# The order of the stages within one step of a software pipeline, reversed on every engine

### What does this kernel compute?

```python
edge_index = jnp.stack([src, dst])
x = layernorm(x + L0(x, edge_index, W, b))              # SAGE: mean of neighbours, matmul, relu, row norm
x = layernorm(x + L1(x, edge_attr_64, W, A, src, dst))  # attention over edges, segment softmax
x = layernorm(x + L2(x, edge_index, edge_weight, ...))  # two blocks: layer norm, GCN, relu, residual; then a matmul
x = layernorm(x + L3(x, edge_index, W1, ..., W2, ...))  # two GAT layers with four heads, elu after each
return x

# inside: gather, scale, sum by destination
msg = h[src] * norm[:, None]
out = jax.ops.segment_sum(msg, col, num_segments=n)
```

### Which lines change?

`in_turn` goes through each engine's list from its end, so that within a step the stages with the smallest lag come first. The stages, their lags, their waits and their buffers are the same, and so is the set of stages in each step. Generators still run after the plain stages of the step, their turns in the reversed order too.

```diff
     def step(i, r):
         running = []
-        for lag, kind, f in stages:
+        for lag, kind, f in reversed(stages):
             if (r - lag) % 2 == kind and (not isinstance(i, int) or 0 <= i * SL + r - lag < NG):
                 running.append(f(Turn(i, r - lag)))
```

### Where does the old version spend its time?

How to read it: one execution, slowest core, us unless ns; L and a number is a source line. 1 busy time by engine, 2 the same in 40 slices (tenths; PEclk the granted TensorE clock), 3 DMA queues, 4 the chain that set the end, 5 groups by cost and what they waited for, 6 DMA issues and landing times. The chain is left out here.

```text
span 7314.0 us, 109133 instructions
## 1 busy us (share of the span) xinstructions
PE 4829.6 (66%) x24742; PEld 3946.8 (54%) x24742; DVE 4695.4 (64%) x16823; ACT 3394.9 (46%) x6840; POOL 3323.9 (45%) x3190
## 2 busy tenths in 40 slices
PE   3840006999960999989999999995099980222222
PEld 3310004777750888878888788885088880122221
DVE  5860005989931599978888666661299940777776
ACT  0000004888810377755555333340055520599998
POOL 0077776777565222222221222217443347466665
PEclk5555557999955799999999999995599975555555
DMA  2000003666530466667777555543076640355554
GB/s 56 1 2 1 1 1 111 192 188 187 162 106 2 131 225 221 219 207 242 238 244 231 193 183 182 182 152 95 9 220 208 206 162 3 126 183 182 182 181 139
DMA packets 639919, 1052.05 MB, mean 144 GB/s; under 512 B 207401, under 2 KB 216443, under 8 KB 635166
## 3 DMA queue, kind: packets, MB, share of 16 engines
q1 hardware_dynamic: 506078, 786.06, 31.8%
q0 software_dynamic: 133312, 261.08, 13.1%
HBM read 627.49 MB, written 420.63 MB: 143 GB/s over the span
## 5 line engine op out<-in xcount | busy, mean ns | idle before, releaser
L2291 PE MATMUL pg<-rows,hot 128*128 128x256 f32 x792 | 368.1, 561 | 739.6 <-DVE ag L2381 712.9
L931 POOL DMA_INDIRECT rows<-t_p,srcpos x396 | 420.6, 1062 | 544.0 <-PE pg L2292 315.0
L2291 PEld LDWEIGHTS pg<-rows,hot 128*128 128x128 f32 x792 | 166.1, 261 | 750.1 <-issue 718.7
L1101 ACT ACTIVATE aT<-pa 128x512 f32<-128x512 f32 x99 | 58.6, 592 | 1073.9 <-PE pa L1066 1073.9
L1066 PE MATMUL pa<-hot,rows 128*128 128x128 f32 x792 | 106.8, 279 | 680.2 <-DMA rows<-in_x_dram,src 680.2
L931 POOL DMA_INDIRECT rows<-t_xz,srcpos x198 | 197.9, 1000 | 680.3 <-PE pa L1815 547.0
L931 POOL DMA_INDIRECT rows<-t_z,srcpos x198 | 200.7, 1014 | 670.8 <-PE pa L2044 528.7
L1280 POOL DMA_INDIRECT got<-t_scores,srcpos x396 | 423.3, 1069 | 126.3 <-issue 126.3
L1066 PEld LDWEIGHTS pa<-hot,rows 128*128 128x128 f32 x792 | 106.5, 196 | 686.0 <-DMA rows<-in_x_dram,src 680.6
L931 POOL DMA_INDIRECT rows<-t_x,srcpos x198 | 197.7, 998 | 557.5 <-PE pa L1557 398.8
L2400 DVE SCALAR_TENSOR_TENSOR v<-ex,above 128x512 f32<-128x512 f32 x396 | 272.3, 688 | 246.3 <-ACT above L2327 243.0
(11 more groups left out here) (517 smaller groups left out, 17745.8 us busy)
## 6 DMA issues: line engine op xcount, KB each, us to landing
t_x<-x SPq DMA_DIRECT2D x396, 256.0 KB, 2.0
t_p<-p SPq DMA_DIRECT2D x396, 256.0 KB, 2.2
t_y<-y SPq DMA_DIRECT2D x198, 256.0 KB, 3.3
plo<-t_p SPq DMA_DIRECT2D x198, 256.0 KB
phi<-t_p SPq DMA_DIRECT2D x198, 256.0 KB
x<-t_x SPq DMA_DIRECT2D x198, 256.0 KB
slotb<-t_slotrow SPq DMA_DIRECT2D x33, 1152.0 KB
t_xz<-x SPq DMA_DIRECT2D x99, 256.0 KB
```

The costliest lines, as they stand in the source:

```text
L931: pool.indirect_dma_start(out[:, j, :], None, table, bass.IndirectOffsetOnAxis(idx[:, m * GT + j:m * GT + j + 1], 0), bounds_check=table.s ...
L1101: act.activation(aT[s][:], pa[:], ACT.Copy).then_inc(turned_a, 1)
L2291: pe.matmul(pg[:, j, 0:D], hot[s][:, j, :], rows[r][:, j, :], start=True, stop=True)
```

### What were the times without the change?

| | |
|---|---|
| median of three runs | 7320.81 us (7317.38 to 7320.85) |
| the profiled execution's own time | 7315.73 us |
| its span in the profile | 7314.0 us |
| PE (TensorE) busy | 4829.6 us, 66% |
| DVE (VectorE) busy | 4695.4 us, 64% |
| ACT (ScalarE) busy | 3394.9 us, 46% |
| POOL (GpSimd) busy | 3323.9 us, 45% |

### Faster or slower?

Change in run time: +1.2%.

The changed kernel takes 7408.93 us (7405.86 to 7414.41) against 7320.83 us beside it: slower, with a ratio of 1.0122 (95% interval 1.0104 to 1.0139). The profiled span went from 7314.0 to 7405.8 us, +91.8.

The account below looks back on a forecast made before the run. The limiting engine's idle time, 1.0% of the sampled stretches, bounded the gain at some 50 us over six loops of about 5000 us; a fifth credited gave 7321 - 10 = 7311 us, range 7245 to 7370 us.

Parts of the forecast that it names:

- Front-first gives each hand-over to a younger stage more distance.: In all six loops: the producer of the next step's input runs early in its step; no separate size given.
- Both effects should mostly vanish in the depth of the rings.: In the loops: more hand-over distance, against late oldest results and VectorE standing at old stages, mostly vanishes; no separate size.
- The idle time of the limiting engine as the bound on a gain: Sampled loop stretches: 21.4 us idle of 2100, 1.0%; some 50 us at most winnable, about a fifth credited, 10 us.
- The strongest way to the other side: First GAT loop: carry waits behind the older product's closing addition, 99 x 0.68 = 67 us lost, about 7388 us.

### Why was the prediction wrong?

**The main cause.** The change made the attention loop 111 us slower (685.1 to 796.2 us), because TensorE waits about 1.05 us per group for the load of the rows it transposes (97.2 us in 93 waits, none of note before). Three things meet. SyncE's list is written loads first, so that reversing it puts its loads behind its stores, the opposite of what happens to the other engines; TensorE, reversed, takes the transposes first in its step and so wants the load sooner; and ScalarE and VectorE, reversed, make the row block that the store in front of the load waits for late in their step. The load was issued 8.0 us ahead of its use before, 5.3 us with SyncE alone reversed, and with everything reversed TensorE stood there until it landed, 3.46 us after the issue. With SyncE's order put back the loop took 717.0 us, with TensorE's order put back in this loop alone 703.6 us. With SyncE alone reversed the loop took 685.7 us. The two lists of SyncE and TensorE alone, in this loop alone, made it 743.6 us, so the first two things are shown to bring 58.5 us; that the other 53 are the third is read from the timeline and was not tried. The whole kernel stood at 1.0008 and 0.9997 of the time before with SyncE's or TensorE's order put back, but only because 45 us won in the first GAT loop covered what stayed elsewhere.

**"Front-first gives each hand-over to a younger stage more distance."** This is the step that failed: the prediction expected that taking the youngest stages first would have every input made earlier. That fits the lists of the computing engines, which are written oldest stage first; of the list of the engine that issues the transfers the prediction says nothing. On it the change is back-first, and a load and its use moved towards each other from both sides, from 8.0 us to 3.46 us.

**"Both effects should mostly vanish in the depth of the rings."** By this step the prediction put the added waits at next to nothing. The ring of buffers for the loaded rows (`xhi`) has nine, and it did not help: SyncE's waits in the attention loop of the changed kernel are at its stores (222 us for the row block made by ScalarE, 319 us for another), and the profile puts only 2.7 us to a buffer not yet free. The load was late because SyncE, taking its list in order, stood at a store. A deep ring helps only as far as the engine that fills it runs ahead.

**The idle time of the limiting engine as the bound on a gain, 10 us of it credited.** The bound was fair for two loops with a full TensorE: SAGE moved by -2.1 us, the second GCN loop by -3.0. It says nothing on a loss. In a stretch of the attention loop TensorE was busy 495.6 of 500 us, so there was next to no idle time in which an added wait per group could hide.

**The strongest way to the other side, the first GAT loop, +67 us.** The prediction priced a carry that stands behind an addition of 0.68 us in each of 99 groups. That is a loss not far from the measured one by luck, named in the wrong loop. In that loop the new order costs about 0.14 us a group away from the turns of the program loop (its branches back to the start, one after every nine groups), and the loop still got 45 us faster (617.7 to 572.7 us): VectorE idles about 4 us at each of eight turns before (33.5 us in all), and not in the changed kernel (0.2 us). With its four lists alone reversed VectorE still idles there (29.9 us), and the loop took 631.8 us, 14 us more than before. The prediction has no term for the turns.

**What is left.** With SyncE's order put back, 32 us of the attention loop's loss remain. They fall at the loop's eight turns: TensorE's idle time in the loop, nearly all of it waits on VectorE, is 29.6 us against 7.1 before, and VectorE stands at the turn ahead of the one-hot matrix that TensorE's sums need next (36 us; before, 27.1 us ahead of another stage, without TensorE waiting for it). That it was VectorE's new first stage that passes the stall on was read from the trace, not tried by itself. Outside the loops' own measures 29.8 us were added (33.8 with SyncE's order put back, -0.7 with SyncE alone reversed), so they belong to the computing engines' order. They are spread over all seven stretches before, between and behind the loops, 0.9 to 8.0 us in each, and were not taken apart.

### What carries over to other kernels?

Before an order is turned round for all engines, read the list of the engine that issues the transfers by itself: a load that stands behind a store waits for whatever makes the store's data. For each load compare the lead, the time from its issue to its use, with the time to landing (in the attention loop 8.0 against 2.7 us before; after, 3.46 us with TensorE waiting); the ring's depth does not tell it. The Trainium skill's "Perfetto Trace Analysis", section "DMA Optimizations", says that in loops it may make sense to give one issuing engine the inputs and another the outputs. The attention loop agrees in so far as 79 us of its time went away when the one engine took its loads ahead of its stores again, but no run here gave them two engines.

### What did the runs show of the hardware?

At the turn of a program loop VectorE can stand still for about 4 us. In the first GAT loop of the kernel before this is, with the idle time in brackets:

```profile
5576.26 0.17 DVE L2432 COPY sc<-po 128x16 f32<-128x16 f32 x1 [4.15 <-issue]
...
5634.29 0.17 DVE L2432 COPY sc<-po 128x16 f32<-128x16 f32 x1 [4.13 <-issue]
```

The two lie 58 us apart, the time of nine groups, which is one pass of the loop. In the changed kernel this loop has no such stretch, while the last GAT loop shows them (28.7 us ahead of L2367, where the kernel before shows none on that line); there ScalarE sets the pace, and the loop did not get longer (990.6 us before, 986.5 after). The queue of instruction transfers carried 40 packets less in the whole kernel (packets, MB, share; before, then after):

```profile
q14 instruction: 458, 3.75, 0.2%
```
```profile
q14 instruction: 418, 3.42, 0.2%
```

All 40 are missing in the first GAT loop, five for each of the eight turns:

```profile
q14 instruction: 52, 0.43, 0.2%
```
```profile
q14 instruction: 12, 0.10, 0.1%
```

In the other five loops the count is the same before and after. The changed kernel and the two runs that put back only SyncE's order, or only TensorE's in the attention loop, have 418 packets and no stall of VectorE at the turn of the first GAT loop; the kernel before and the other four runs, which reverse only SyncE's lists or lists of one loop, have 458 packets, and the stall. The Trainium skill's "Runtime: NRT & Kernel Launch", section "Instruction fetch mechanics", says that a taken branch to a place outside the small window of fetched instructions stalls the engine until a transfer has brought them. The stalls and the packets of the first GAT loop fit that; that it is the loop's place in the instruction stream which decides was not tried.
